# Last expert stage: which operand of the first layer's matmul stays in TensorE

### Which function is being tuned?

```python
logits = xf @ gate_w + gate_b                      # 3125 x 8 experts
probs = softmax(logits); top2_vals, top2_idx = top_k(probs, 2)
for each expert e:                                 # w1 256x512, w2 512x256
    h = gelu(xf @ W1[e] + b1[e])
    y = h @ W2[e] + b2[e]
    out += (weight of e for this token, 0 if not in its top 2) * y
```

### What was edited?

In the first layer the operands change places: a 128x128 piece of the expert's `w1` is stationary, and `xint` (128 tokens) streams. Its output then has hidden units on the partitions, which is the form that the second layer wants, so the hidden transposes, `hidt` and its copy go, and with them one stage of the pipeline. ScalarE copies the `w1` of the tile's expert into one of two slots, `w1_s`: two before the loop, then one behind each Gelu, for the tile two steps on. `b1` is now needed with one number for each partition and block: 32 rows of 128 are loaded, turned by one transpose ahead of the routing's matmuls, and copied by VectorE; the sum in the loop reads it with a step of 0 over the tokens. The broadcast of `b1` goes.

```diff
-        b1, b2 = t("b1", [P, EXP1, F1], F32), t("b2", [P, EXP1, D], F32)
+        b1_rows, b1 = t("b1_rows", [EXP1 * NF, P], F32), t("b1", [P, EXP1 * NF], F32)
+        w1_s = t("w1_s", [P, 2, 2, F1], F32)
...
+            sp.dma_start(b1_rows[:, :], a["L1_ffn_b1"].rearrange("e (f p) -> (e f) p", p=P)).then_inc(s_b1_rows, 16)
             for e in range(EXP1):
...
-            sp.dma_start(b1[:, :, :].rearrange("p e f -> p (e f)"),
-                         a["L1_ffn_b1"].rearrange("e f -> (e f)").partition_broadcast(P)).then_inc(s_w, 16)
...
+            act.wait_ge(s_tab, 1)
+            experts = experts_of(ENG.Activation)
+            act.wait_ge(s_w, 16 * (2 * EXP1 + 1))
+
+            def slot(s):
+                wait(act, s_hp, s - 1)
+                act.activation(w1_s[:, s % 2, :, :].rearrange("p k f -> p (k f)"),
+                               w1[:, bass.ds(experts[s], 1), :, :].rearrange("p o k f -> p (o k f)"), ACT.Copy
+                               ).then_inc(s_slot, 1)
+            slot(0)
+            slot(1)
             for s in range(NTOP2):
                 act.wait_ge(s_hb, s + 1)
-                wait(act, s_tp, s - 1)
-                act.activation(hid[:, s % 2, :], hb[:, s % 2, :], ACT.Gelu).then_inc(s_g, 1)
+                wait(act, s_yp, s - 1)
+                act.activation(hid[:, s % 2, :, :], hb[:, s % 2, :, :], ACT.Gelu).then_inc(s_g, 1)
+                if s + 2 < NTOP2:
+                    slot(s + 2)
...
+            pe.wait_ge(s_xtc, 2 * len(QUADS))
+            pe.wait_ge(s_b1_rows, 16)
+            pe.transpose(ps_h[0][:, 0:EXP1 * NF], b1_rows[:, :], ident[0:EXP1 * NF, 0:EXP1 * NF]).then_inc(s_b1p, 1)
             pe.wait_ge(s_hot, 1)
...
-            for s in range(NTOP2 + 3):
+            for s in range(NTOP2 + 2):
...
                     pe.wait_ge(s_xc, r + 1)
+                    pe.wait_ge(s_slot, r + 1)
                     wait(pe, s_hb, r - 1)
-                    for k in range(2):
-                        mm = pe.matmul(ps_h[v][:, :], xint[:, v, k, :],
-                                       w1[:, bass.ds(experts[r], 1), k, :].rearrange("p o f -> p (o f)"),
-                                       start=(k == 0), stop=(k == 1))
+                    for f in range(NF):
+                        for k in range(2):
+                            mm = pe.matmul(ps_ht[v][:, f, :], w1_s[:, v, k, f * P:(f + 1) * P], xint[:, v, k, :],
+                                           start=(k == 0), stop=(k == 1))
                     mm.then_inc(s_hp, 1)
-                if 2 <= s <= NTOP2 + 1:
+                if s >= 2:
                     r, v = s - 2, (s - 2) % 2
                     pe.wait_ge(s_g, r + 1)
-                    wait(pe, s_tc, r - 1)
-                    for f in range(NF):
-                        mm = pe.transpose(ps_ht[v][:, f, :], hid[:, v, f * P:(f + 1) * P], ident[:, :])
-                    mm.then_inc(s_tp, 1)
-                if s >= 3:
-                    r, v = s - 3, (s - 3) % 2
-                    pe.wait_ge(s_tc, r + 1)
                     wait(pe, s_yc, r - 1)
...
+            dve.wait_ge(s_b1p, 1)
+            dve.tensor_copy(b1[:, :], ps_h[0][:, 0:EXP1 * NF]).then_inc(s_b1c, 1)
             o.did(dve.tensor_scalar(away[:, :], valid[:, :], -float(2 * NTOP2 * P), float(2 * NTOP2 * P),
...
-                    dve.tensor_tensor(hb[:, v, :], ps_h[v][:, :],
-                                      b1[:, bass.ds(experts[r], 1), :].rearrange("p o f -> p (o f)"),
-                                      ALU.add).then_inc(s_hb, 1)
-                if 2 <= s <= NTOP2 + 1:
-                    r, v = s - 2, (s - 2) % 2
-                    dve.wait_ge(s_tp, r + 1)
-                    wait(dve, s_yp, r - 1)
-                    dve.tensor_copy(hidt[:, v, :, :], ps_ht[v][:, :, :]).then_inc(s_tc, 1)
+                    dve.tensor_tensor(hb[:, v, :, :], ps_ht[v][:, :, :],
+                                      by_expert[:, bass.ds(experts[r], 1), :].rearrange("p o (f n) -> p (o f) n", n=1)
+                                      .to_broadcast([P, NF, P]), ALU.add).then_inc(s_hb, 1)
```

More of the change, by code:

```diff
@@ L2708, in experts_top2 @@
                for w, n in ((w1_all, 3), (w2_all, 2))]
-        b1, b2 = t("b1", [P, EXP1, F1], F32), t("b2", [P, EXP1, D], F32)
+        b1_rows, b1 = t("b1_rows", [EXP1 * NF, P], F32), t("b1", [P, EXP1 * NF], F32)
+        b2 = t("b2", [P, EXP1, D], F32)
+        w1_s = t("w1_s", [P, 2, 2, F1], F32)
         xin = t("xin", [P, XR, D], F32)
         xint = t("xint", [P, 2, 2, P], F32)
-        room = t("room", [P, 6 * F1], F32)
-        hb, hid, hidt = (room[:, k * 2 * F1:(k + 1) * 2 * F1].rearrange("p (u f) -> p u f", u=2) for k in range(3))
-        hidt = hidt.rearrange("p u (f n) -> p u f n", n=P)
+        room = t("room", [P, 4 * F1], F32)
+        hb, hid = (room[:, k * 2 * F1:(k + 1) * 2 * F1].rearrange("p (u f n) -> p u f n", u=2, n=P) for k in range(2))
         hot_p = room[:, 0:2 * CT * P].bitcast(BF16).rearrange("p (u k n) -> p u k n", u=2, n=P)
@@ L2729, in experts_top2 @@
         s_got = [sem(f"e_got{k}") for k in range(NB)]
-        s_xp, s_xc, s_hp, s_hb, s_g, s_tp, s_tc, s_yp, s_yc, s_one, s_sum, s_out = (
-            sem("e_" + n) for n in ("xp", "xc", "hp", "hb", "g", "tp", "tc", "yp", "yc", "one", "sum", "out"))
+        s_xp, s_xc, s_hp, s_hb, s_g, s_yp, s_yc, s_one, s_sum, s_out = (
+            sem("e_" + n) for n in ("xp", "xc", "hp", "hb", "g", "yp", "yc", "one", "sum", "out"))
+        s_b1_rows, s_b1p, s_b1c, s_slot = (sem("e_" + n) for n in ("b1_rows", "b1p", "b1c", "slot"))
         QUADS = [range(t0, min(t0 + QUAD, NT)) for t0 in range(0, NT, QUAD)]
@@ L2878, in _ @@
             experts = experts_of(ENG.PE)
-            pe.wait_ge(s_w, 16 * (2 * EXP1 + 2))
+            pe.wait_ge(s_w, 16 * (2 * EXP1 + 1))
             pe.wait_ge(s_found, 1)
-            for s in range(NTOP2 + 3):
+            for s in range(NTOP2 + 2):
                 if s < NTOP2:
@@ L2891, in _ @@
                     pe.wait_ge(s_xc, r + 1)
+                    pe.wait_ge(s_slot, r + 1)
                     wait(pe, s_hb, r - 1)
-                    for k in range(2):
-                        mm = pe.matmul(ps_h[v][:, :], xint[:, v, k, :],
-                                       w1[:, bass.ds(experts[r], 1), k, :].rearrange("p o f -> p (o f)"),
-                                       start=(k == 0), stop=(k == 1))
+                    for f in range(NF):
+                        for k in range(2):
+                            mm = pe.matmul(ps_ht[v][:, f, :], w1_s[:, v, k, f * P:(f + 1) * P], xint[:, v, k, :],
+                                           start=(k == 0), stop=(k == 1))
                     mm.then_inc(s_hp, 1)
-                if 2 <= s <= NTOP2 + 1:
+                if s >= 2:
                     r, v = s - 2, (s - 2) % 2
                     pe.wait_ge(s_g, r + 1)
-                    wait(pe, s_tc, r - 1)
-                    for f in range(NF):
-                        mm = pe.transpose(ps_ht[v][:, f, :], hid[:, v, f * P:(f + 1) * P], ident[:, :])
-                    mm.then_inc(s_tp, 1)
-                if s >= 3:
-                    r, v = s - 3, (s - 3) % 2
-                    pe.wait_ge(s_tc, r + 1)
                     wait(pe, s_yc, r - 1)
                     for f in range(NF):
-                        mm = pe.matmul(ps_y[v][:, 0:D], hidt[:, v, f, :],
+                        mm = pe.matmul(ps_y[v][:, 0:D], hid[:, v, f, :],
                                        w2[:, bass.ds(experts[r], 1), f, :].rearrange("p o d -> p (o d)"),
@@ L3083, in _ @@
             dve.wait_ge(s_tab, 1)
+            dve.wait_ge(s_b1c, 1)
+            by_expert = b1[:, :].rearrange("p (e f) -> p e f", f=NF)
             experts = experts_of(ENG.DVE)
-            dve.wait_ge(s_w, 16 * (2 * EXP1 + 2))
-            for s in range(NTOP2 + 3):
+            dve.wait_ge(s_w, 16 * (2 * EXP1 + 1))
+            for s in range(NTOP2 + 2):
                 if s < NTOP2:
@@ L3095, in _ @@
                     wait(dve, s_g, r - 1)
-                    dve.tensor_tensor(hb[:, v, :], ps_h[v][:, :],
-                                      b1[:, bass.ds(experts[r], 1), :].rearrange("p o f -> p (o f)"),
-                                      ALU.add).then_inc(s_hb, 1)
-                if 2 <= s <= NTOP2 + 1:
-                    r, v = s - 2, (s - 2) % 2
-                    dve.wait_ge(s_tp, r + 1)
-                    wait(dve, s_yp, r - 1)
-                    dve.tensor_copy(hidt[:, v, :, :], ps_ht[v][:, :, :]).then_inc(s_tc, 1)
-                if s >= 3:
-                    r = s - 3
+                    dve.tensor_tensor(hb[:, v, :, :], ps_ht[v][:, :, :],
+                                      by_expert[:, bass.ds(experts[r], 1), :].rearrange("p o (f n) -> p (o f) n", n=1)
+                                      .to_broadcast([P, NF, P]), ALU.add).then_inc(s_hb, 1)
+                if s >= 2:
+                    r = s - 2
```

### What does the profiler show before the change?

The page is one execution under the profiler, slowest core; times in us unless marked ns, Lnnn a source line. Parts: engine busy times, 40 slices in busy tenths (PEclk is TensorE's granted clock), DMA queues, the critical chain, the costliest instruction groups (busy, mean ns, idle before and its releaser), DMA issues. The chain is left out here.

```text
span 2751.4 us, 59642 instructions
## 1 busy us (share of the span) xinstructions
PE 2373.4 (86%) x16218; PEld 1902.1 (69%) x16218; DVE 1881.6 (68%) x6983; ACT 1417.1 (52%) x4559; POOL 1272.7 (46%) x1302
## 2 busy tenths in 40 slices
PE   5985869998876998767999999999999999249994
PEld 3884537876643565435999999999999998126663
DVE  8785799999876333355666666666666665874445
ACT  1781004444422222245888888888888886621110
POOL 1346777777763774134444444444444440005441
PEclk9786679999987999888999999999999998569997
DMA  5303334434433345134222222222222243162224
GB/s 176 100 29 104 102 97 101 104 101 104 106 115 102 105 160 184 39 108 119 72 72 72 73 72 73 71 73 72 72 72 72 72 72 110 53 219 70 66 60 157
DMA packets 252542, 261.41 MB, mean 95 GB/s; under 512 B 143396, under 2 KB 202783, under 8 KB 251844
## 3 DMA queue, kind: packets, MB, share of 16 engines
q0 software_dynamic: 57344, 151.11, 19.7%
q1 hardware_dynamic: 191572, 103.26, 13.3%
q10 hardware_dynamic: 3312, 3.28, 0.3%
HBM read 198.46 MB, written 59.06 MB: 94 GB/s over the span
## 5 line engine op out<-in xcount | busy, mean ns | idle before, releaser
L2293 POOL DMA_INDIRECT l_rows<-xl_tab,l_ra x454 | 442.6, 975 | 571.4 <-DMA l_ra<-rec_a 461.8
L2434 DVE CUSTOM_DVE_ANT_0 l_junk<-l_ps_lb,l_pen 128x256 bf16<-128x256 f32 x908 | 331.3, 421 | 282.3 <-PE l_ps_lb L2396 280.8
L1014 POOL DMA_INDIRECT room_a<-h_tab,c_rec x432 | 439.4, 1017 | 136.9 <-issue 77.7
L1061 PE MATMUL c_ps<-room_a 128*128 128x256 f32 x864 | 310.0, 448 | 83.1 <-DVE room_a L1343 49.6
L1061 PEld LDWEIGHTS c_ps<-room_a 128*128 128x128 f32 x864 | 161.1, 210 | 181.6 <-DVE room_a L1343 128.3
L1031 ACT ACTIVATE s_cum<-iota_f,c_row_f 128x128 f32<-128x128 f32 x391 | 122.8, 389 | 311.3 <-PE c_ps_s L1099 204.9
L2366 PE MATMUL l_ps_ag<-l_val,l_hot 128*128 128x260 f32 x908 | 256.5, 405 | 0.1
L2331 ACT ACTIVATE l_val<-l_rows,l_val 128x64 f32<-128x64 f32 x908 | 241.7, 337 | 7.4
L2321 ACT ACTIVATE room_a<-room_a,l_cexp x908 | 241.3, 345 | 1.3 <-issue 1.3
L2356 PE MATMUL l_bank_l<-g_att_d,l_rz 128*128 128x4 f32 x1816 | 240.5, 253 | 0.4 <-ACT l_rz L2343 0.4
L2396 PE MATMUL l_ps_lb<-ident,l_ls 128*128 128x128 f32 x1816 | 235.2, 273 | 0.0
(11 more groups left out here) (596 smaller groups left out, 5466.6 us busy)
## 6 DMA issues: line engine op xcount, KB each, us to landing
m_w<-in_L_ffn_w SPq DMA_DIRECT2D x16, 1024.0 KB, 7.9
rec_a<-room_a SPq DMA_DIRECT2D x114, 102.0 KB
l_ra<-rec_a SPq DMA_DIRECT2D x227, 51.0 KB, 2.1
e_w<-in_L_ffn_W SPq DMA_DIRECT2D x16, 512.0 KB, 12.1
l_rows<-xl_tab,l_ra POOLq DMA_INDIRECT x454
room_a<-h_tab,c_rec POOLq DMA_INDIRECT x432, 2.8
xrr_tab<-q_xrr SPq DMA_DIRECT2D x25, 256.0 KB, 2.0
f_xrr<-xrr_tab SPq DMA_DIRECT2D x5, 1280.0 KB, 13.2
```

What stands on the lines that cost most here:

```text
L1014: pool.indirect_dma_start(rows[:, u, :], None, K["h_tab"], bass.IndirectOffsetOnAxis(ap=rec[:, n % RSLOTS, k, 0:1].bitcast(I32), axis=0)). ...
L1061: pe.matmul(ps[s % NB][:, :], hot[:, u, :], rows[:, s % RU, :], start=True, stop=True).then_inc(s_agg, 1)
L2293: pool.indirect_dma_start(rows[:, u, j, :], None, K["xl_tab"], bass.IndirectOffsetOnAxis(ap=ra[:, u, j, A_SRC:A_SRC + 1].bitcast(I32), axi ...
L2434: dve.tensor_tensor_reduce(junk[:, h, :], ps_lb[:, h, :], pen[:, v3, :], 1.0, -3.0e38, ALU.add, ALU.max, tmax[:, v3, h:h + 1]).then_inc(S[ ...
```

### What were the times without the change?

| | us |
|---|---|
| runs of the kernel before | 2756.12, 2756.62, 2776.38; median 2756.62 |
| the profiled execution | 2753.45, of which the span of the profile is 2751.4 |
| the last stage, in that span | from about 2414 to the end |
| its loop, from the first input transposes to the last second layer | 2476.2 to 2712.0 |
| TensorE busy over the whole span | 2373.4 (86%) |

### What did the forecast say?

TensorE's streamed columns were taken to bound the last expert stage. Start 2.8 us plus loop 221.15 less 203.3 gave a 20.7 us gain, taken from the 2756.62 us median: 2736 us, range 2728 to 2750 for 8 in 10.

### Faster or slower?

Run time went down by 0.66%.

The changed kernel takes 2739.46 us (median of 9 runs; 2733.63 to 2750.75) against 2756.2 of the kernel before (median of 9). The ratio is 0.9934, with a 95% interval of 0.9917 to 0.9952: 13 to 23 us faster, in the middle 18 (16.7 by the medians). The forecast was 2736, 20.7 us faster. A second comparison gave 0.9928 (0.9903 to 0.9953).

The account below looks back on a forecast made before the run.

Parts of the forecast that it names:

- The bound: Last expert stage's loop: TensorE is bound by streamed columns, 0.84 ns each, with weight loads hidden and other engines having room.
- The pair of load and stream: Turned first layer: load and stream run side by side, 0.111 us a pair (0.1075 to 0.124), 16 pairs taking 1.78 us.
- The serial rival: First layer: loads and streams run one after the other, step 5.45 us, 2829 us total; chance 0.08 with its milder form.
- The step: One loop step on TensorE: 0.22 transposes, 1.78 first layer, 1.73 second layer, 3.73 us in all against 4.11 before.
- ScalarE: Slot copy of w1 behind each Gelu: 1.06 us, ScalarE's step 1.69 us, costing nothing in the loop or at its start.
- The bias: Routing before the loop: the added b1 transpose and VectorE copy cost 0, at most 0.37 us if not hidden at all.
- The start: Start of the loop: the first second layer begins 2.8 us earlier, where the first hidden transposes stood, 2486.19 instead of 2489.00.
- The sum: Whole kernel: start gain 2.8 plus loop 221.15 less 203.3 us gives 20.7 us faster, 2736 us.
- What would show it: Signs in the profile after, among them step 3.73 us, first second layer near 2486, table's last instruction before the loop unmoved.

Follow-up runs that it names:

- the three halved kernels: Changed kernel with first-layer streams cut to 64 columns, weight loads cut to 64 columns, or both: 2740.33, 2756.55 and 2710.27 us, one run each.

### Why was the prediction right?

- **The bound.** TensorE's own work and no other engine's: putting 0.43 us of transposes back gives 0.44 a step back, while 0.68 us on VectorE and 0.95 on ScalarE cost nothing. In the turned first layer it is no longer columns alone: with the streams halved and the loads whole, the step stayed at 3.73.
- **The pair of load and stream.** Forecast 0.111 us from the loads behind 64-column streams, first layer 1.78; measured 0.112 and 1.79. The reading behind it, that the longer of load and stream counts, is what the three halved kernels show. The serial rival (0.2185 a pair, step 5.45) is refuted: 0.112 is barely over one of the two. The Trainium skill ("TensorE: Matmul & The Clock Gate", Part 3, "What overlaps and what doesn't") states that a weight load overlaps a matmul in flight only when its row group differs. All loads here take all 128 rows, so this 0.112 doesn't agree with it, and the measurement decides.
- **The step.** 3.73 forecast, 3.73 measured. From the first to the last second layer 203.3 forecast, 203.6 measured; from the last but one to the last, which has to wait for its Gelu, 2.1 forecast, 2.15 measured (2693.99 to 2696.14).
- **ScalarE.** Copy 1.06 forecast, 1.04 measured, and no table load between Gelu and Copy; even two copies a step fitted. At the start, both slots were done at 2484.27 + 2.00 = 2486.27, 1.35 us ahead of the first layer that needs the first; 1.4 forecast.
- **The bias.** VectorE's copy of 128x32 took 0.41 us, a little over the 0.37 that the prediction gave as its most. From the stage's first matmul to the loop it is 57.9 to 58.1 us before and 58.1 after: hidden, as forecast.
- **The start.** 2.8 us forecast, from one profile. From the first input transposes to the first second layer the first profiles give 12.77 and 8.45, so 4.3; but the granted clock rose at different points of the two starts. Over the stretch from 5 to 10 us behind the first input transposes it was 0.57 in that profile of the kernel before, and 0.91 in its second and in the changed kernel. Where it was 0.91 the start went from 11.15 to 8.45, so 2.7. Where it was 0.57 it went from 12.77 to the 10.00 of the kernel with VectorE's copy put back, so 2.8. The term held; what the prediction lacked is that the clock doesn't rise at the same point in every execution, which moves the start by some 1.6 us.
- **The sum.** 20.7 us forecast. The loops of profiles whose clock rose alike give 20.2 (232.3 to 212.1) and 20.3 (233.9 to the 213.6 with VectorE's copy put back), the times 18 (13 to 23).
- **What would show it.** Two of the signs failed, for one reason: the first second layer stood at 2492.50 and not near 2486, and the table's last instruction before the loop moved from 2474.79 to 2482.60. The stage began 7.6 us later in that profile, and three profiles of the kernel before spread as far.

### What carries over to other kernels?

Where TensorE's timeline has no hole, price a change in it by loads and streams: per pair the longer of the two, here 0.11 us for a 128x128 f32 load beside 128 columns or fewer. Turning the matmul round cost 0.07 us a step, as its streams were still about as long as its loads, and what it made superfluous on TensorE was the gain. Work moved to an engine off the bound is free only while that engine's step stays under the bound's; write down that limit, as a second copy was free here and four were not. And compare the changed stage between fixed points of its own, since the stages ahead moved its place in the span by over ten microseconds from run to run, and between profiles whose clock rose alike, since that moved its start by another 1.6.

### What did the runs show of the hardware?

- Narrower loads made the step longer. With pieces of 64 columns amid pieces of 128, the step rose from 3.73 to 4.03 us at an unchanged pace, all of it at the two edges where the width changes; there the first load of a layer starts with the layer and not 0.10 us ahead of it. No run changes the width without halving the work, so that the width is the cause is argued, not shown.
- The granted clock rose at different points of the loop's start in executions of one kernel: the first first layer took 3.62 us in one profile of the kernel before, and 3.01 and 3.03 in the two others. With TensorE kept busy ahead of the loop, in one profile, the clock stood at 1.00 from its beginning and the layer took 2.02.
- Copies on ScalarE whose records last 1.04 us follow each other every 0.95 to 0.96 us.
